# A four-batch, two-layer transformer kernel on one core: first-phase loads shared by three queues, second half of the pairs behind the first

### Which function is being tuned?

```python
# layer 0 attention, x already normalised
k_eff = (W_dq.T @ W_uq.T @ W_uk).reshape(nh, hs, n_kvl)
v_eff = transpose((W_uv.T @ W_o.T).reshape(n_kvl, nh, hs), (1, 0, 2))
c_kv = x @ W_dkv.T
q = (x @ W_dq.T @ W_uq.T).reshape(B, T, nh, hs)
q_lat = einsum('bqhd,hdl->bhql', q, k_eff)
attn = softmax(where(causal, einsum('bhql,bkl->bhqk', q_lat, c_kv) / sqrt(hs), -inf))
y = einsum('bhql,hld->bqhd', einsum('bhqk,bkl->bhql', attn, c_kv), v_eff)

# the whole
x = x + L0_attn(layernorm(x)); x = x + x_norm @ int4(kernel) + bias + (x_norm @ a) @ b
x = x + L1_attn(layernorm(x)); x = x + spikes(square(relu(x_norm @ W_fc.T)) @ W_proj.T)
```

### What does the change do?

The weight loads are split between SyncE's and ScalarE's queues, and batch 1's input goes to ScalarE's. GpSimd issues the spare rows of stack 0 (VectorE zeroes their sources), and builds the masks only after the first half of K is issued. The chain of weight products is reordered, with a semaphore for `uq_t` and `qk_t` each, so that `v_eff` is computed beside `k_eff_t` and batch 0's transposes follow the second product. On SyncE's queue the first half of Q is followed by the eight circulant copies, then the second half of Q, once the first half of Q and K has landed, the spare rows of stack 1, the four `hankel` loads, the biases, and then the first maxima; `x_added` is loaded behind them. The second half of K waits in the same way on GpSimd's queue. Batch 1 is no longer split by VectorE and ScalarE but by GpSimd, after its last K transfer.

```diff
-SETUP_AFTER = {"weights_1": "weights_turned", "weights_2": "weights_1", "weights_3": "weights_2",
-               "low_rank": "weights_turned"}
-START = [("q", "norm", 0), ("w", "weights_turned", 0), ("w", "weights_1", 0), ("q", "scale", 0), ("w", "weights_2", 0),
-         ("q", "turn", 0), ("w", "weights_3", 0), ("q", "norm", 1), ("q", "scale", 1), ("q", "q", 0), ("q", "k", 0),
-         ("q", "v", 0), ("q", "turn", 1), ("q", "q", 1), ("q", "k", 1)]
+SETUP_AFTER = {"weights_3": "weights_2", "low_rank": "weights_turned"}
+START = [("w", "weights_turned", 0), ("w", "weights_1", 0), ("w", "weights_2", 0), ("q", "turn", 0), ("w", "weights_3", 0),
+         ("q", "q", 0), ("q", "k", 0), ("q", "v", 0), ("q", "turn", 1), ("q", "q", 1), ("q", "k", 1)]
...
                 sp.dma_start(x[:], x_in[batch].rearrange("(b p) c -> p b c", p=P)).then_inc(loaded, 16)
             load_x(x_normed[0], 0, x_normed_loaded[0])
-            for loaded, weights in ((w_loaded[0], ((raw_uq, w_uq), (raw_o, w_o), (raw_a, ffn_a))),
-                                    (w_loaded[1], ((raw_dq, w_dq), (raw_uv, w_uv))),
-                                    (w_loaded[2], ((raw_dkv, w_dkv), (raw_uk, w_uk), (raw_b, ffn_b), (raw_int4, ffn_w)))):
+            for loaded, weights in ((w_loaded[0], ((raw_o, w_o), (raw_a, ffn_a))), (w_loaded[1], ((raw_uv, w_uv),)),
+                                    (w_loaded[2], ((raw_b, ffn_b), (raw_int4, ffn_w)))):
                 for dst, src in weights:
                     sp.dma_start(dst[:], src).then_inc(loaded, 16)
-            load_x(x_normed[1], 1, x_normed_loaded[1])
-            load_x(x_added, 0, x_added_loaded)
-
-            def load_spare(n):
-                for stack, rows in ((q_stack[n], (spare_q, spare_none)), (k_stack[n], (spare_k, minus_ones))):
-                    for k in range(2):
-                        sp.dma_start(stack[SPARE + k:P:TERM_STEP, :, :], to_pairs(rows[k])).then_inc(spare_loaded[n], 16)
-
             sp.sem_inc(stored, 16)
-            sp.wait_ge(spare_made, SPARE_MADE)
-            load_spare(0)
...
                 elif h == 0:
                     sp.wait_ge(low_ready[(0, "q")], 1)
+                elif part == 0:
+
+                    for t in "qk":
+                        sp.wait_ge(first_loaded[(t, 0)], STACK_DONE)
                 for dst, src in first_rows("q", h, part):
                     sp.dma_start(dst, src).then_inc(first_loaded[("q", h)], 16)
...
-                    sp.wait_ge(middle_ready[(l, t)], run - 1 if chain == "q" else run + 1)
+                    sp.wait_ge(middle_ready[(l, t)], run if chain == "q" else run + 1)
...
-            for h in range(2):
-                for part in range(3):
-                    load_first_q(h, part)
-            load_spare(1)
+            for part in range(3):
+                load_first_q(0, part)
             for w, c in enumerate((wq_c, wk_c, wv_c, wo_c)):
                 twice = circ_ap[w:w + 1, :].rearrange("o (r n) -> o r n", r=2)
                 for r in range(2):
                     sp.dma_start(twice[:, r, :], c.rearrange("(o n) -> o n", o=1)).then_inc(doubled, 16)
-            for k, b in enumerate((wq_b, wk_b)):
-                sp.dma_start(bias_rows[:, k, :], b.rearrange("(o n) -> o n", o=1)).then_inc(hankel_loaded, 16)
-            load_max_rows(0)
+            for part in range(3):
+                load_first_q(1, part)
+            for stack, rows in ((q_stack[1], (spare_q, spare_none)), (k_stack[1], (spare_k, minus_ones))):
+                for k in range(2):
+                    sp.dma_start(stack[SPARE + k:P:TERM_STEP, :, :], to_pairs(rows[k])).then_inc(spare_loaded[1], 16)
             sp.wait_ge(doubled, 16 * 8)
             for w in range(4):
                 window = bass.AP(tensor=circ_ap.tensor, offset=w * 2 * P, ap=[[1, P], [1, P]])
                 sp.dma_start(hankel[:, w, :], window).then_inc(hankel_loaded, 16)
+            for k, b in enumerate((wq_b, wk_b)):
+                sp.dma_start(bias_rows[:, k, :], b.rearrange("(o n) -> o n", o=1)).then_inc(hankel_loaded, 16)
+            load_max_rows(0)
+            load_x(x_added, 0, x_added_loaded)
...
             inverse_std("q", 0)
-            for a in range(2):
-                rows, cols = slice(HALF * a, HALF * a + HALF), slice(HALF * a, HALF * a + P)
-                pool.tensor_copy(mask_qk[rows, :], above[rows, cols]).then_inc(consts_ready, 1)
-                pool.wait_ge(consts_ready, 4 + 2 * a)
-                pool.tensor_copy(mask_kq[rows, :], below[rows, cols]).then_inc(consts_ready, 1)
-                pool.wait_ge(consts_ready, 5 + 2 * a)
-
-            for tile in (spare_q, spare_none, minus_ones):
-                pool.memset(tile[:], 0.0).then_inc(spare_made, 1)
-            pool.wait_ge(spare_made, 3)
             def blocks_of(tile, half):
                 return tile[:].rearrange("p (b h q) -> p b h q", b=BLOCKS, h=2)[:, :, half, :]
...
+            pool.wait_ge(spare_zeroed, 3)
             for a in range(2):
...
+            inverse_std("q", 1)
             for a in range(2):
                 pool.affine_select(out=blocks_of(spare_k, 1), in_=blocks_of(spare_k, 1), pattern=[[-1, BLOCKS], [0, HALF]],
                                    compare_op=ALU.not_equal, fill=1.0, base=-HEAD_DIM * a, channel_multiplier=1
                                    ).then_inc(spare_made, 1)
-                pool.wait_ge(spare_made, 9 + a)
-
+                pool.wait_ge(spare_made, 6 + a)
+            for stack, rows in ((q_stack[0], (spare_q, spare_none)), (k_stack[0], (spare_k, minus_ones))):
+                for k in range(2):
+                    pool.dma_start(stack[SPARE + k:P:TERM_STEP, :, :], to_pairs(rows[k])).then_inc(spare_loaded[0], 16)
...
                     pool.wait_ge(max_loaded["qk".index(t)], 32)
-                    pool.wait_ge(first_high[t], 2)
+                    pool.wait_ge(act_read, ACT_AT[("q", t, 1)] + 1)
                 elif part == 1:
-                    pool.wait_ge(act_read, ACT_AT[("q", t, 1)] + 1)
+                    pool.wait_ge(middle_ready[(0, t)], 1)
...
             def split(chain, t, run):
                 key = (0 if chain == "q" else 1, t)
-                if (chain, run) == ("q", 1):
-                    return
-
-                middle_runs = run - 1 if chain == "q" else run + 1
+
+                middle_runs = run if chain == "q" else run + 1
...
                 elif h == 0:
                     pool.wait_ge(low_ready[(0, "k")], 1)
+                elif part == 0:
+                    for t in "qk":
+                        pool.wait_ge(first_loaded[(t, 0)], STACK_DONE)
                 for dst, src in first_rows("k", h, part):
                     pool.dma_start(dst, src).then_inc(first_loaded[("k", h)], 16)
-            inverse_std("q", 1)
-            for h in range(2):
-                for part in range(3):
-                    load_first_k(h, part)
+            for part in range(3):
+                load_first_k(0, part)
+            for a in range(2):
+                rows, cols = slice(HALF * a, HALF * a + HALF), slice(HALF * a, HALF * a + P)
+                pool.tensor_copy(mask_qk[rows, :], above[rows, cols]).then_inc(consts_ready, 1)
+                pool.wait_ge(consts_ready, 4 + 2 * a)
+                pool.tensor_copy(mask_kq[rows, :], below[rows, cols]).then_inc(consts_ready, 1)
+                pool.wait_ge(consts_ready, 5 + 2 * a)
+            for part in range(3):
+                load_first_k(1, part)
+            for t in "qk":
+                split("q", t, 1)
...
                 if name == "weights_turned":
-                    pe.wait_ge(consts_ready, 1)
-                    pe.wait_ge(w_loaded[0], 16 * 3)
+                    pe.wait_ge(w_loaded_act[0], 16)
                     pe.transpose(bank[0:LATENT, 0:P], raw_uq[:], ident[:])
+                    pe.wait_ge(w_loaded[0], 16 * 2)
                     pe.transpose(bank[:, P:2 * P], raw_o[:], ident[:])
                     last = pe.transpose(bank[0:RANK, 2 * P:3 * P], raw_a[:], ident[:])
                 elif name == "weights_1":
-                    pe.wait_ge(w_loaded[1], 16 * 2)
-                    pe.matmul(bank[:, 0:P], raw_dq[:], uq_t[:], start=True, stop=True)
+                    pe.wait_ge(w_loaded_act[1], 16)
+                    pe.wait_ge(uq_ready, 1)
                     pe.matmul(bank[:, P:2 * P], uq_t[:], raw_dq[:], start=True, stop=True)
-                    last = pe.matmul(bank[0:LATENT, 2 * P:3 * P], raw_uv[:], o_t[:], start=True, stop=True)
+                    last = pe.matmul(bank[:, 0:P], raw_dq[:], uq_t[:], start=True, stop=True)
                 elif name == "weights_2":
-                    pe.wait_ge(w_loaded[2], 16 * 4)
-                    pe.matmul(bank[0:LATENT, 0:P], raw_uk[:], qk_t[:], start=True, stop=True)
+                    pe.wait_ge(w_loaded[1], 16)
+                    pe.wait_ge(act_read, ACT_AT[("w", "weights_turned", 0)] + 1)
```

(71 more changed lines are left out.)

### Where does the old version spend its time?

One profiled execution on the slowest core, in us unless ns is written; L12 is line 12 of the kernel. 1 busy time (PEld: TensorE's weight loads), 2 busy tenths in 40 slices (PEclk: granted clock), 3 DMA queues, 4 the chain that ended last, 5 costly groups with the idle time before them and its releaser, 6 DMA issues.

```text
span 471.6 us, 9105 instructions
## 1 busy us (share of the span) xinstructions
PE 398.5 (85%) x3376; PEld 163.2 (35%) x3376; DVE 362.5 (77%) x799; ACT 292.7 (62%) x621; POOL 151.0 (32%) x189
## 2 busy tenths in 40 slices
PE   4657989998988999999888888879999889998783
PEld 2323444554444331234434232222323222232361
DVE  5384886787698889966854979998995899956346
ACT  2403667675865577897555456768778557787430
POOL 7602233323435242013333362223130330207025
PEclk9965999998999899999999599999999989999976
DMA  3664421330141022103110013100311000000000
GB/s 93 112 112 93 100 48 45 93 83 2 21 118 35 3 68 69 36 1 80 36 35 2 1 38 99 35 1 2 81 33 36 1 3 23 2 1 2 22 1 23
DMA packets 25280, 19.91 MB, mean 42 GB/s; under 512 B 4418, under 2 KB 24532, under 8 KB 25236
## 3 DMA queue, kind: packets, MB, share of 16 engines
q1 hardware_dynamic: 24276, 16.97, 15.3%
q0 software_dynamic: 960, 2.36, 2.0%
HBM read 3.59 MB, written 1.05 MB: 10 GB/s over the span
## 4 chain that ended last, share of the span: by engine, by line
PE 47%; DVE 31%; ACT 10%; issue 5%; POOL 4%; DMA 2%; POOLq 0%; SPq 0%; DVEq 0%; ACTq 0%
DVE row_max L1095 19%; PE heads_bank L1001 14%; PE bank_dve L939 9%; ACT probs L1360 6%; PE bank_act L913 4%; PE bank_act L807 3%; PE bank_act L837 2%; PE bank_dve L776 2%; PE bank_act L771 2%; PE bank_dve L954 2%; PE bank_dve L984 2%; DMA q_stack<-max_rows 2%; PE bank_act L829 1%; PE bank_act L954 1%; DVE max_parts L1102 1%
## 5 line engine op out<-in xcount | busy, mean ns | idle before, releaser
L1095 DVE TENSOR_REDUCE row_max<-bank_dve 128x1 f32<-128x512 f32 (+2 forms) x448 | 267.7, 645 | 58.0 <-PE bank_dve L954 35.1
L1360 ACT ACTIVATE probs<-bank_act 128x512 f32<-128x512 f32 (+1 forms) x448 | 224.6, 576 | 91.6 <-PE bank_act L954 50.3
L939 PE MATMUL bank_dve<-k_stack,q_stack 62*128 62x512 bf16 (+3 forms) x512 | 151.0, 359 | 28.2 <-DVE row_max L1095 18.9
L913 PE MATMUL bank_act<-q_stack,k_stack 64*128 64x512 bf16 (+3 forms) x512 | 129.6, 349 | 6.5 <-issue 2.9
L1001 PE MATMUL heads_bank<-probs,v_ones 128*18 128x512 f32 (+3 forms) x1024 | 117.6, 530 | 0.5 <-ACT probs L1360 0.2
L939 PEld LDWEIGHTS bank_dve<-k_stack,q_stack 62*128 62x128 bf16 x512 | 39.6, 95 | 166.1 <-DVE row_max L1095 137.5
L954 PE MATMUL bank_dve<-mask_qk,pick 64*128 64x64 bf16 (+1 forms) x384 | 42.9, 207 | 0.0
L913 PEld LDWEIGHTS bank_act<-q_stack,k_stack 64*128 64x128 bf16 x512 | 33.6, 94 | 25.7 <-ACT probs L1360 10.9
L954 PE MATMUL bank_act<-mask_kq,pick 64*128 64x64 bf16 (+1 forms) x384 | 41.3, 204 | 0.0
L954 PEld LDWEIGHTS bank_dve<-mask_qk,pick 64*128 64x128 bf16 x384 | 31.8, 100 | 5.8 <-issue 1.7
L954 PEld LDWEIGHTS bank_act<-mask_kq,pick 64*128 64x128 bf16 x384 | 29.7, 97 | 8.1 <-issue 1.6
(11 more groups left out here) (228 smaller groups left out, 451.8 us busy)
## 6 DMA issues: line engine op xcount, KB each, us to landing
k_stack<-parts_k SPq DMA_DIRECT2D x36, 128.0 KB, 3.0
q_stack<-parts_q SPq DMA_DIRECT2D x36, 128.0 KB, 2.4
x_normed<-in_L_attn_x_dram SPq DMA_DIRECT2D x4, 256.0 KB, 4.3
x_added<-in_L_attn_x_dram SPq DMA_DIRECT2D x4, 256.0 KB, 3.4
q_stack<-max_rows SPq DMA_DIRECT2D x64, 4.0 KB
k_stack<-minus_ones SPq DMA_DIRECT2D x6, 128.0 KB, 3.4
q_stack<-parts_q SPq DMA_DIRECT2D x12, 64.0 KB, 3.2
k_stack<-parts_k POOLq DMA_DIRECT2D x12, 64.0 KB, 3.0
```

The source lines that it names most:

```text
L913: return pe.matmul(bank_of(("E", slot, t))[:, k * width:(k + 1) * width], k_stack[n][lo:lo + ROWS, pair, kb * P:(kb + 1) * P], q_stack[n][ ...
L939: return pe.matmul(bank_of(("M", slot, u))[:, k * width:(k + 1) * width], q_stack[n][lo:lo + MAX_ROW, pair, qb * P:(qb + 1) * P], k_stack[ ...
L1095: dve.tensor_reduce(to, scores, AX_X, ALU.max).then_inc(dve_read, 1)
L1360: act.activation(probs[slot % P_RING][:, begin:begin + len(js) * width], act_bank(use)[:, 0:len(js) * width], ACT.Exp).then_inc(act_read, 1)
```

### How fast was the old version?

| | |
|---|---|
| time, median of 3 | 473.95 us (472.02 to 474.18) |
| the profiled execution's own time / its span | 473.47 us / 471.6 us |
| busy share of the span: PE, DVE, ACT, POOL | 85%, 77%, 62%, 32% |
| the chain that ended last, by engine | PE 47%, DVE 31%, ACT 10%, issue 5%, POOL 4%, DMA 2% |
| PE busy in 0-10, 10-20, 20-30, 30-40, 40-50 us | 3.39, 7.33, 5.10, 6.75, 8.33 us |
| granted TensorE clock in those stretches | 1.00, 1.00, 0.80, 0.50, 0.68 |

### Did it help?

Run time went up by 0.69%.

The changed kernel takes 476.50 us (median of 6 executions, 475.13 to 479.19) beside 473.12 us before; the ratio is 1.0069 with a 95% interval of 1.0039 to 1.0099. Timed a second time it took 476.37 us (12 executions) beside 473.52 us, ratio 1.0058 (1.0023 to 1.0094). The profiled execution took 475.13 us, its span is 473.2 us.

What follows compares the result with a forecast made beforehand. The prediction took the start to be bound by the chain from the weights to the split Q, then by SyncE's queue. ScalarE's first fill about 3 us earlier gave 474.0 - 3 = 471.0 us, between 467.5 and 474.0.

Steps and rivals of the forecast that it cites:

- the work ahead of Q gets shorter: Start of the kernel: weight products reordered and loaded from two queues bring Q's first cast to about 12.1 instead of 14.58.
- that an earlier issue of Q brings the first fill forward by as much: First Q transfer at about 12.7, 3.9 us earlier, so the first fill moves from 25.79 to about 22.
- the length of SyncE's queue: First Q transfer to first maxima: 12.7 + 22.0 + 1.8 = 36.5 instead of 38.53, 2.0 us earlier.
- the term of the Q transfers: In SyncE's queue: the twelve Q issues, 10.5 us before, may save another 1 us when spread out.
- The term of `hankel`: In SyncE's queue ahead of the first maxima: the change adds 1.8 us of `hankel` loads.
- that a shift of the start is carried to the end one for one: Behind the first exponential, TensorE and VectorE run phase after phase and carry the start's shift, about 3 us, to the end.
- The way to a slower outcome that the prediction named: GpSimd delivers batch 1 late or slows VectorE, second half of pairs late: 3 us lost and 3 more, 477; slower 0.07.

### Why was the prediction wrong?

**Main cause.** SyncE issues in program order, and the change puts the four `hankel` loads, made for the circulant weights of layer 1, ahead of the first maxima, for which the whole attention waits. Put alone into the kernel before, that order raised the time from 472.3 to 479.5 us (ratio 1.0131, 1.0093 to 1.0169), with TensorE's first fill for ScalarE 2.7 us later. With the maxima issued right behind Q in the changed kernel, and so ahead of `hankel`, the bias rows and the spare rows of stack 1, its ratio went from 1.0069 to 0.9954. In the changed kernel the maxima are ready at 35.74 us, 0.6 us earlier than before, and are issued at 38.94, 0.4 us later than before. That is how the 0.6 us still left there of the shorter work ahead of Q were lost. Why the time then rose by some 3 us, with the first fill for ScalarE only 0.4 to 1.4 us later, is in part open (below).

**Right: the work ahead of Q gets shorter.** The forecast was Q's first cast at 12.1 us instead of 14.58; it came at 12.94. The transposes start at 8.63 instead of 10.61 once they no longer stand behind all weight products, and Q is issued at 13.55 instead of 16.55 (forecast 12.7).

**Wrong: that an earlier issue of Q brings the first fill forward by as much.** 25.79 was to become about 22; it became 25.05. The prediction took the queue in which the spare rows stood as what delayed Q. What delays it is the 16 DMA engines: the queue with the spare rows takes 72% to 77% of all engines' time for 6 to 7 us in either kernel, with 0.54 and 0.55 MB, while all queues together move 92 GB/s, and in the changed kernel SyncE's queue with Q's packets gets 5.3% beside it, so that SyncE needed 9.02 us for six issues that take 3.76 us later, when no spare rows are under way. With the spare rows put back into SyncE's queue, Q was issued 2 us later and the fill came at 24.21; with half of the spare rows taken out of that stretch, it came at 21.86. The spare rows start 0.7 us earlier in the changed kernel (12.66 against 13.35), about the 0.74 us gained; but in another execution of the changed kernel they started at 12.56 and the fill came at 25.66, so that match may be chance. The Trainium skill says this in "DMA: Bandwidth & Descriptors", section "Issuing engines are not separate DMA queues": transfers started by the scalar, sync or gpsimd engine run on the same 16 DMA engines and interleave, and starting them on several engines only saves the issuing time. The trace agrees with it: with the spare rows in GpSimd's queue at 76.6% of the engines' time, SyncE's queue got the 5.3% above.

**Wrong: the length of SyncE's queue.** The sum was 22.0 us from the first Q transfer to the maxima, plus 1.8 us for `hankel`, less about 1 us, which makes 22.8 us; it measured 25.4 us (13.55 to 38.94). The largest error is the term of the Q transfers: their twelve issues took 10.5 us before, were to take 1 us less, and took 12.8 us (9.02 and 3.76), as the first six ran beside the spare rows. The term of `hankel` came from a place where nothing was in the way (1.82 us); in the changed kernel these loads follow straight on the spare rows of stack 1, which fill the engines again, and took 3.54 us in one execution and 4.48 in another. Meanwhile there was a saving on the copies of the circulant vectors (4.9 us instead of 7.3), for which the sum had nothing. With these errors the first fill for ScalarE was forecast about 3 us earlier than 41.26 and came at 41.61, and at 42.68 in another execution.

**Wrong: that a shift of the start is carried to the end one for one.** In the two profiled executions the changed kernel is 0.1 and 0.6 us behind by the fourth of its 32 groups of slots, and 2.0 and 4.5 us behind at the last. The difference arises between 235 and 257 us and at about 310 us, where TensorE's granted clock drops below 1.00 (0.93 and 0.91 in the first of them, 1.00 and 1.00 in the kernel before). With `hankel` moved ahead in the kernel before, a lag of 2.7 us at the first fill for ScalarE became 6.2 us of time; with the changed kernel's maxima issued right behind Q and half of its spare rows moved behind K, a lead of 6.0 us became 2.9 us. Part goes with the clock: over all executions the time falls by 2.8 us for each 0.01 of mean granted clock. But at equal mean clock the changed kernel is still 1.8 us slower, so the mean clock isn't the whole account. That a late start causes the lower clock in those two places isn't shown: against the one profiled execution of the kernel before, all nine others, those with a start 2 to 6 us earlier too, lose 1.5 to 3.7 us in the first place and 1.0 to 1.5 us in the second. How typical that one execution is there is open. Filling the wait before the first fill for ScalarE with matmuls didn't change the length of the first stretch at 1.2 GHz (23.9 us with and without), nor the time.

**The way to a slower outcome that the prediction named** was not the one taken. It had the loss come from GpSimd delivering batch 1 or the second half of the pairs late. GpSimd ends the split of batch 1 at 35.0 us and then sits idle until the first maxima have landed (42.06), and TensorE has no wait for the second half.

### What carries over to other kernels?

Before moving transfers to another queue, ask what the 16 DMA engines are doing in that stretch; where they were full here, another queue mostly changed who waits (the first fill came at 25.05 us beside 25.79), and fewer bytes ahead of the first use helped (21.86). In a queue that issues in order, put what the critical chain waits for ahead of everything that isn't due yet, and look as well at the next due transfer: moving the backlog behind the first maxima in the kernel before made the second ones 7.3 us late. Price an issue from a place with the same traffic around it: six Q issues cost 3.8 us, or 9.0 beside the spare rows, and four `hankel` issues 1.8 to 5.8 us.

### What did the runs show of the hardware?

- Copies of the spare rows within the core's memory, read from 16 partitions, took 131 ns for a packet of 1 KB and 636 ns for one of 4 KB; Q's and K's, read from 64 partitions, took 48 and 181 ns. That the number of partitions is the reason wasn't tried.
- An issue of SyncE lasts longer while the DMA engines are busy: beside the spare rows one Q issue took 3.1 us where 0.57 to 0.60 is usual.
- Executions of one and the same kernel had mean granted clocks of 0.926 to 0.949 (the kernel before, 69 executions), with times from 470.1 to 477.2 us. The Trainium skill, "TensorE: Matmul & The Clock Gate", section "What's actually happening", says that what the clock gate watches runs free and isn't reset when a kernel starts, so that the moment of a change varies between executions. The traces agree that it varies: the changed kernel's first stretch at 1.2 GHz began at 24.3 us in one execution and at 23.7 in another. That this makes the spread of the times isn't shown.
